# A graph attention kernel on one core: z and the sums of a step in one PSUM bank each, and leaky relu from a copy

**Profile.** The page is one execution under the profiler, slowest core; times in us unless marked ns, Lnnn a source line. Parts: engine busy times, 40 slices in busy tenths (PEclk is TensorE's granted clock), DMA queues, the critical chain, the costliest instruction groups (busy, mean ns, idle before and its releaser), DMA issues. The chain is left out here.

```text
span 2430.2 us, 69178 instructions
## 1 busy us (share of the span) xinstructions
PE 2257.5 (93%) x14421; PEld 1612.0 (66%) x14422; DVE 1453.8 (60%) x4173; ACT 1339.5 (55%) x3905; POOL 1716.2 (71%) x1914
## 2 busy tenths in 40 slices
PE   3968999989998999899989998999899989999978
PEld 2745666667766777677767666776677667767756
DVE  4734566656665656565656665665566655656677
ACT  2714555546654665565646554656565655565653
POOL 3777777777777777777777777777777777777301
PEclk9978999989999999999999999999999999999999
DMA  6244454445444545445545554454454444445217
GB/s 199 81 109 115 111 119 112 111 113 116 113 113 113 117 112 115 113 115 113 113 111 118 111 112 113 115 113 113 113 116 113 112 113 115 112 113 114 66 40 135
DMA packets 329535, 272.80 MB, mean 112 GB/s; under 512 B 182183, under 2 KB 300616, under 8 KB 328834
## 3 DMA queue, kind: packets, MB, share of 16 engines
q1 hardware_dynamic: 262734, 144.04, 26.6%
q0 software_dynamic: 60704, 120.20, 20.7%
q10 hardware_dynamic: 5652, 3.68, 0.5%
HBM read 256.21 MB, written 19.40 MB: 113 GB/s over the span
## 5 line engine op out<-in xcount | busy, mean ns | idle before, releaser
L780 POOL DMA_INDIRECT xl_g<-xl_table,src_tab x1708 | 1631.6, 955 | 522.9 <-issue 510.4
L850 PE MATMUL banks<-msg,onehot 128*128 128x177 f32 x3416 | 642.0, 330 | 31.0 <-DVE acc L967 22.6
L850 PEld LDWEIGHTS banks<-msg,onehot 128*128 128x128 f32 x3416 | 520.0, 191 | 201.3 <-issue 145.0
L900 ACT ACTIVATE relu<-banks 128x256 f32<-128x256 f32 x854 | 319.0, 382 | 568.7 <-PE banks L805 526.1
L888 ACT ACTIVATE distance<-iota_n,minus_slot 128x128 f32<-128x128 f32 x1708 | 540.9, 389 | 0.4
L805 PEld LDWEIGHTS banks<-ident,xl_g 128*128 128x128 f32 x3416 | 424.6, 195 | 163.5 <-issue 132.6
L805 PE MATMUL banks<-ident,xl_g 128*128 128x128 f32 x3416 | 507.6, 293 | 17.1 <-DMA xl_g<-xl_table,src_tab 17.0
L953 DVE TENSOR_SCALAR onehotT<-slot_bc,node_of 128x512 bf16<-128x512 bf16 x427 | 160.0, 375 | 553.0 <-DMA slot_bc<-slot_dram 523.5
L796 PE MATMUL banks<-onehotT,xr_parts 128*128 128x256 bf16 x2562 | 383.5, 279 | 58.5 <-issue 28.0
L987 DVE SCALAR_TENSOR_TENSOR uT<-banks,relu 128x256 f32<-128x256 f32 x854 | 328.3, 416 | 142.5 <-issue 124.0
L796 PEld LDWEIGHTS banks<-onehotT,xr_parts 128*128 x2562 | 246.0, 98 | 159.1 <-issue 93.7
(11 more groups left out here) (195 smaller groups left out, 1392.6 us busy)
## 6 DMA issues: line engine op xcount, KB each, us to landing
slot_bc<-slot_dram SPq DMA_DIRECT2D x427, 128.0 KB
xl_g<-xl_table,src_tab POOLq DMA_INDIRECT x1708
attrT<-in_attr_cols SPq DMA_DIRECT2D x854, 32.0 KB
rbf<-in_edge_attr SPq DMA_DIRECT2D x854, 32.0 KB
masks<-masks_dram SPq DMA_DIRECT2D x864, 12.1 KB
out<-in_x SPq DMA_DIRECT2D x16, 336.0 KB
out<-result POOLq DMA_DIRECT2D x6, 896.0 KB, 9.2
xl_table<-lr_sb SPq DMA_DIRECT2D x49, 64.0 KB, 1.5
```

The source lines that it names most:

```text
L780: pool.indirect_dma_start(out=xl_g[:, k % RING, t], out_offset=None, in_=xl_table, in_offset=bass.IndirectOffsetOnAxis(ap=src_tab[:, e:e + ...
L850: mm = nc.tensor.matmul(U_ps[h], onehot[:, j % 2, t], msg[:, j % 2, t], start=i == 0, stop=i == PT - 1)
L900: nc.scalar.activation(relu[:, h], z_ps[h], ACT.Relu, scale=1.0 - SLOPE).then_inc(relu_ready, 2 + h)
```

**Starting point.**

| what | value |
|---|---|
| time, median of 3 runs | 2433.46 us (2432.34 to 2439.15) |
| the profiled execution: its own time, its span | 2432.17 us, 2430.2 us |
| mean granted TensorE clock | 0.97 |
| busy share PE, PEld, DVE, ACT, POOL | 93%, 66%, 60%, 55%, 71% |
| xl_g gathers, POOL: count, mean of one | 1708, 955 ns |
| attrT matmuls, PE: records, busy in all, mean of one | 1708, 304.4 us, 433 ns |
| xl_g matmuls, PE | 3416, 507.6 us, 293 ns |
| sums (msg by onehot), PE | 3416, 642.0 us, 330 ns |
| relu from PSUM, ACT | 854, 319.0 us, 382 ns |
| uT, DVE | 854, 328.3 us, 416 ns |

**Reference program.**

```
h   = relu(layernorm(x));  xm = h @ W_n2m.T
xl  = xm @ Wl.T + bl;  xr = xm @ Wr.T + br          # [nodes, 128]
e   = edge_attr @ W_r2m.T @ We.T                    # [edges, 128], 32 attributes an edge
z   = xl[src] + xr[dst] + e
u   = leaky_relu(z, 0.2)
logits = einsum("ehd,hd->eh", u, att)               # a logit for each edge and head
p   = exp(logits - segment_max(logits, dst)[dst])
alpha = p / segment_sum(p, dst)[dst]
out = segment_sum(xl[src] * alpha, dst) + bias
x   = x + out @ W_m2n.T
# besides, a loop edge for each node whose attributes are the mean over its edges
```

**Modification.** Both pieces of z now lie side by side in one PSUM bank, and two banks are used in turn; the same holds for the sums. z is signalled once per step. The attributes of the two pieces lie beside each other on the same 32 partitions, so that one matmul of 512 columns replaces two of 256 columns on different partitions. ScalarE copies z to SBUF (one instruction of 512 columns in place of two of 256), and VectorE computes max(z, 0.2 z) from the copy, in place of 0.2 z from PSUM plus relu(0.8 z). The sums of a step are added to `acc` one turn later, and TensorE waits for the add of two steps before. The ring of slot rows shrinks from 8 to 4.

```diff
-SRING = 8
+SRING = 4
+SUM_LAG = LAG + 2
...
-        attrT = sb("attrT", [SPLIT * D_RBF, TRING, PIECE])
-        relu = sb("relu", [P, SPLIT, PIECE])
+        attrT = sb("attrT", [D_RBF, TRING, GROUP])
+        z_copy = sb("z_copy", [P, 2, GROUP])
...
-        z_ps = [banks[:, h, 0:PIECE] for h in range(SPLIT)]
+        z_ps = [banks[:, par] for par in (0, 1)]
...
-        U_ps = banks[:, 2, P:P + AGG], banks[:, 5, 0:AGG]
+        U_ps = [banks[:, 2 + 3 * par, 0:SPLIT * AGG].rearrange("p (h c) -> p h c", h=SPLIT) for par in (0, 1)]
...
-        first, last_turn = -2, STEPS + LAG + 1
+        first, last_turn = -2, STEPS + SUM_LAG
...
-        FORTH, BACK, ENDS, CHAIN, SPREAD, RAISE, TURN, SCALE, RESCALE = 1, 2, 3, 4, 5, 6, 7, 8, 9
+        FORTH, BACK, ENDS, CHAIN, SPREAD, RAISE, TURN, SCALE, RESCALE = 1, 2, 3, 4, 5, 6, 7, 8, 10
...
                     pe.wait_ge(ohT_ready, k + 1)
+                    if inside(k - 2, STEPS):
+                        pe.wait_ge(z_copied, k - 1)
                     for h in range(SPLIT):
-                        if inside(k - 1, STEPS):
-                            pe.wait_ge(u_ready, Z * (k - 1) + (2, Z)[h])
                         for part in range(PARTS):
-                            nc.tensor.matmul(z_ps[h], parts_of(xr_parts, w[h], part),
-                                             onehotT[:, n4, h * PIECE:(h + 1) * PIECE], start=part == 0, stop=False)
+                            nc.tensor.matmul(z[:, h * PIECE:(h + 1) * PIECE], parts_of(xr_parts, w[h], part),
+                                             onehotT[:, n4, h * PIECE:(h + 1) * PIECE],
+                                             start=h == 0 and part == 0, stop=False)
...
-                    for h in range(SPLIT):
-                        q = slice(h * D_RBF, (h + 1) * D_RBF)
-                        nc.tensor.matmul(z_ps[h], Wc[q], attrT[q, s % TRING], start=False, stop=False)
+                    nc.tensor.matmul(z, Wc[0:D_RBF], attrT[:, s % TRING], start=False, stop=False)
...
-                        mm.then_inc(z_done, 2 + h)
+                    mm.then_inc(z_done, 1)
...
+                    if inside(k - LAG - 2, STEPS):
+                        pe.wait_ge(added, TICK * (k - LAG - 1))
                     for h in range(SPLIT):
-                        if inside(k - LAG - 1, STEPS):
-                            pe.wait_ge(added, TICK * (k - LAG - 1) + (1, TICK)[h])
                         for i in range(PT):
...
-                            mm = nc.tensor.matmul(U_ps[h], onehot[:, j % 2, t], msg[:, j % 2, t],
+                            mm = nc.tensor.matmul(U_ps[j % 2][:, h], onehot[:, j % 2, t], msg[:, j % 2, t],
                                                   start=i == 0, stop=i == PT - 1)
...
-                    for h in range(SPLIT):
-                        act.wait_ge(z_done, Z * k + (2, Z)[h])
-                        if inside(k - 1, STEPS):
-                            act.wait_ge(u_ready, Z * (k - 1) + (2, Z)[h])
-                        nc.scalar.activation(relu[:, h], z_ps[h], ACT.Relu, scale=1.0 - SLOPE).then_inc(relu_ready, 2 + h)
+                    act.wait_ge(z_done, k + 1)
+                    if inside(k - 2, STEPS):
+                        act.wait_ge(u_ready, k - 1)
+                    nc.scalar.activation(z_copy[:, s % 2], z_ps[s % 2], ACT.Copy).then_inc(z_copied, 1)
...
-                a = k - LAG - 1
+                a = k - SUM_LAG
...
-                    for h in range(SPLIT):
-                        dve.wait_ge(relu_ready, Z * k + (2, Z)[h])
-                        if h == 0 and inside(k - 2, STEPS):
-                            dve.wait_ge(L_done, k - 1)
-                        nc.vector.scalar_tensor_tensor(out=uT[:, s % 2, h * PIECE:(h + 1) * PIECE], in0=z_ps[h],
-                                                       scalar=SLOPE, in1=relu[:, h], op0=ALU.mult, op1=ALU.add
-                                                       ).then_inc(u_ready, 2 + h)
+                    dve.wait_ge(z_copied, k + 1)
+                    if inside(k - 2, STEPS):
+                        dve.wait_ge(L_done, k - 1)
+                    z = z_copy[:, s % 2]
+                    nc.vector.scalar_tensor_tensor(out=uT[:, s % 2], in0=z, scalar=SLOPE, in1=z,
+                                                   op0=ALU.mult, op1=ALU.max).then_inc(u_ready, 1)
```

More of the change, by code:

```diff
@@ L705, in edge_loop @@
         FULL, GATHERED = SPLIT * 16, TILES * 16
-        (set_up, acc_zero, ohT_ready, node_saved, z_done, relu_ready, u_ready, L_done, dist_ready, oh_ready,
+        (set_up, acc_zero, ohT_ready, node_saved, z_done, z_copied, u_ready, L_done, dist_ready, oh_ready,
          attr_ready, msg_ready, agg_done, added, forth_done, run_done, ends_done, seq_ready, seq_half, seq_done,
@@ L709, in edge_loop @@
          last_ready, weight_ready, wT_done, spread_done, factor_ready, rescaled, x_set) = map(sem, (
-             "set_up", "acc_zero", "ohT_ready", "node_saved", "z_done", "relu_ready", "u_ready", "L_done",
+             "set_up", "acc_zero", "ohT_ready", "node_saved", "z_done", "z_copied", "u_ready", "L_done",
              "dist_ready", "oh_ready", "attr_ready", "msg_ready", "agg_done", "added", "forth_done", "run_done",
@@ L719, in edge_loop @@
         SET_UP, ACC_PARTS = 4, 7
-        TICK, Z = 3, 5
-        first, last_turn = -2, STEPS + LAG + 1
+        TICK = 3
+        first, last_turn = -2, STEPS + SUM_LAG
         looped = (4 * BATCH - 1, STEPS - 2)
-        FORTH, BACK, ENDS, CHAIN, SPREAD, RAISE, TURN, SCALE, RESCALE = 1, 2, 3, 4, 5, 6, 7, 8, 9
+        FORTH, BACK, ENDS, CHAIN, SPREAD, RAISE, TURN, SCALE, RESCALE = 1, 2, 3, 4, 5, 6, 7, 8, 10
         def batch_at(s, r, piece):
@@ L748, in _ @@
                     if inside(k - TRING, STEPS):
-                        sp.wait_ge(z_done, Z * (k - TRING + 1))
+                        sp.wait_ge(z_done, k - TRING + 1)
                         sp.sem_inc(z_seen, 1)
                     for h, e in enumerate(edges):
-                        sp.dma_start(attrT[h * D_RBF:(h + 1) * D_RBF, s % TRING], attr_cols[:, bass.DynSlice(e, PIECE)]
+                        sp.dma_start(attrT[:, s % TRING, h * PIECE:(h + 1) * PIECE], attr_cols[:, bass.DynSlice(e, PIECE)]
                                      ).then_inc(turned_in[s % TRING], 16)
@@ L790, in _ @@
                     w = entries(nc, mybir.EngineType.PE, win_tab, k, WINDOWS - 1)
+                    z = z_ps[s % 2]
                     pe.wait_ge(ohT_ready, k + 1)
+                    if inside(k - 2, STEPS):
+                        pe.wait_ge(z_copied, k - 1)
                     for h in range(SPLIT):
-                        if inside(k - 1, STEPS):
-                            pe.wait_ge(u_ready, Z * (k - 1) + (2, Z)[h])
                         for part in range(PARTS):
-                            nc.tensor.matmul(z_ps[h], parts_of(xr_parts, w[h], part),
-                                             onehotT[:, n4, h * PIECE:(h + 1) * PIECE], start=part == 0, stop=False)
+                            nc.tensor.matmul(z[:, h * PIECE:(h + 1) * PIECE], parts_of(xr_parts, w[h], part),
+                                             onehotT[:, n4, h * PIECE:(h + 1) * PIECE],
+                                             start=h == 0 and part == 0, stop=False)
                     pe.wait_ge(turned_in[s % TRING], (r * (UNROLL // TRING) + s // TRING + 1) * FULL)
-                    for h in range(SPLIT):
-                        q = slice(h * D_RBF, (h + 1) * D_RBF)
-                        nc.tensor.matmul(z_ps[h], Wc[q], attrT[q, s % TRING], start=False, stop=False)
+                    nc.tensor.matmul(z, Wc[0:D_RBF], attrT[:, s % TRING], start=False, stop=False)
                     pe.wait_ge(gathers[s % RING], (r * (UNROLL // RING) + s // RING + 1) * GATHERED)
@@ L804, in _ @@
                         for i in range(PT):
-                            mm = nc.tensor.matmul(z_ps[h][:, i::PT], xl_g[:, s % RING, i * SPLIT + h], ident[:],
-                                                  start=False, stop=i == PT - 1)
-                        mm.then_inc(z_done, 2 + h)
+                            mm = nc.tensor.matmul(z[:, h * PIECE + i:(h + 1) * PIECE:PT], xl_g[:, s % RING, i * SPLIT + h],
+                                                  ident[:], start=False, stop=h == SPLIT - 1 and i == PT - 1)
+                    mm.then_inc(z_done, 1)
                 b = batch_at(s, r, ENDS)
@@ L830, in _ @@
                     b, par = r * (UNROLL // BATCH) + (s - 1) // BATCH, (s - 1) // BATCH % 2
-                    pe.wait_ge(u_ready, Z * k)
+                    pe.wait_ge(u_ready, k)
                     if i == 0 and inside(b - 2, BATCHES):
@@ L844, in _ @@
                     pe.wait_ge(oh_ready, TICK * (k - LAG + 1))
+                    if inside(k - LAG - 2, STEPS):
+                        pe.wait_ge(added, TICK * (k - LAG - 1))
                     for h in range(SPLIT):
```

(24 more changed lines are left out.)

**Effect.** Slower: a run takes 2.6% more time than it did.

| kernel | time, median | ratio to before, 95% interval |
|---|---|---|
| before, in the same comparison | 2435.35 us | 1 |
| after | 2499.96 us (2495.57 to 2504.05) | 1.026 (1.0245 to 1.0275) |

The change costs 65 us: slower, on the side that was forecast (2483 us) and inside the range.

A forecast was written before the change was run, and what follows sets the result against it. GpSimd's gathers set the pace, with TensorE barely behind. About +100 us for the merged attrT matmul, less shorter waits, slack and drains, left +50 us: 2483 us, range 2428 to 2530.

The forecast's parts named there:

- TensorE has almost nothing to spare: Edge loop: GpSimd's four gathers allow a 5.04 us turn; TensorE, 4.35 us undisturbed, comes close through batch work, pauses and clock.
- The term of the attrT matmul: TensorE's edge loop: one 512-column matmul cannot overlap with its neighbours, +0.22 to +0.25 us a turn, about +100 us.
- The term of the pauses: Edge loop: waits on gathers (-11 us), uT (-8), sums (-10), GpSimd's slack and shorter drains (perhaps -20) offset the longer matmul.
- The sums a turn later: Sums run a bank ahead, but TensorE's awaited sum is still added in the same VectorE turn; sum waits fall 10 us.
- ScalarE's and VectorE's work to lie off the path: Edge loop: the change shortens work of these two engines, which lie off the path of GpSimd and TensorE; no size given.
- The strongest way to the other side: TensorE's pauses hide the longer matmul, it follows the gathers, lag shrinks from 16 to about 4 us: 2421 us; faster 0.17.

**Why the prediction was right.**

**The main cause.** The change merged two attrT matmuls of 256 columns, which ran at the same time on different rows of the array, into one of 512 columns. TensorE's step from the attrT matmul to the next group grew from 0.63 to 1.05 us in each of 427 turns. With this alone put into the kernel before (two matmuls on the same rows, nothing else changed) the time went to 2508.2 us, 3.0% up, against 2.6% for the whole change. The step was 1.05 us there too, so the loss is that of the overlap, and not of the width or of the bank. The Trainium skill, "TensorE: Matmul & The Clock Gate", Part 3 on packing small matmuls, says that matmuls on distinct groups of 32 rows run concurrently; the 0.63 us against 1.05 us agree. The Trainium skill's page "PSUM — Partial Sum Buffer", in the section "PSUM bank collisions raise a hardware error", adds that different row tiles must not access one PSUM bank at the same time. By it, putting both pieces of z into one bank gives the overlap up by necessity; no run here shows it, and overlapping in one bank was not tried.

**"TensorE has almost nothing to spare" was half right.** The prediction said that GpSimd's gathers allow a turn of 5.04 us and that TensorE comes close to that. It did come close, but not by work alone. TensorE's own work was 4.35 us and about 0.36 us of batch work a turn (a batch of 8 turns had 1.48 + 0.53 + 0.87 us of extra matmuls), 4.71 us in all; the rest up to the 5.09 us that a turn took were pauses, with a small share from a granted clock below full (0.97 on average, 0.977 in the kernel after). The pauses were slack that a longer turn could use up. They went with a wait of VectorE: between 250 and 2200 us it stood idle for 470.6 us in the kernel before until the slots' load was there. In the run with the overlap alone lost, where every wait was kept, that idle time fell to 22.2 us. So the pauses needed no cure by double banks: a longer turn covers them. The slack swallowed most of the new work: 0.42 us x 427 = 179 us were added, a turn grew by only 0.15 us, and 64 us remained. Why the slots' load arrived late by just that much was not isolated.

**The term of the attrT matmul was mis-sized.** The prediction put it at +0.22 to +0.25 us a turn; it measured 0.42. It took 0.9 us for 512 columns after removing a fill of 0.2 us, and set that against 0.63 us, which still held its own fill (and even that difference is 0.27 us, a little over the term). Taken the same way on both sides, the fill drops out, and what stays is 1.05 - 0.63 = 0.42 us for 256 columns more; of the 0.63 us this leaves 0.21 us, so the fill itself was well estimated.

**The term of the pauses was mis-sized in the other direction.** The prediction let 50 us come back from waits and slack; of 179 us, 115 did not reach the end. The two errors nearly cancel, and this is why 2483 us came close to 2500: the direction was foreseen for the right reason, the closeness is luck.

**The sums a turn later.** The prediction said that TensorE still waits for an add in the same turn of VectorE. With the sums put back as before the kernel took 2500.27 us, against 2499.96 us for the whole change: no difference.

**A second cost was not foreseen.** The prediction took ScalarE's and VectorE's work to lie off the path. VectorE's new uT reads both operands from SBUF, and a gather that begins while it runs is held: 51 of the 52 gathers that began within the first 0.09 us of a uT took 1.42 to 1.47 us in place of 0.94. The mean of 1708 gathers rose from 955 to 980 ns, which gave GpSimd 1673.6 - 1631.6 = 42 us more to do; some 32 us of it lie in gathers that began during a uT, the rest in gathers that began during other instructions of VectorE. With uT's first operand taken from PSUM the gathers were back at 955 to 957 ns. This cost is hidden in the measured outcome, since it lies beside the other and not behind it: with the gathers mended alone the kernel stayed at 2500.67 us (2.5% over before), with the overlap mended alone it fell only to 2469.82 us (1.5% over), with both mended it took 2427.32 us, 0.5% under the kernel before on its chip. Either bound alone keeps the kernel above the one before. The Trainium skill, "SBUF — State Buffer", section "Who interferes with whom", says that a VectorE instruction with two SBUF inputs contends with a GpSimd instruction that reads SBUF, and that the one that issues second is held until the first ends. The trace agrees on who is held: a gather that began 0.07 us after uT, with 0.62 us of it still ahead, grew by 0.49 us.

**The strongest way to the other side** was that pauses shrink until the longer matmul hides, giving 2421 us. The pauses did shrink: what a turn took beyond TensorE's own work fell from 5.09 - 4.71 = 0.38 us to 5.24 - 5.13 = 0.11 us. It was not enough, as the matmul cost nearly twice what was forecast. Nor would a hidden matmul have led there, since with the overlap given back the slower gathers alone held the kernel at 2469.82 us.

**What to carry to other kernels.**

Two small matmuls on different rows of the array, with a bank each, cost 0.63 us here, and 1.05 us on the same rows. Before merging them and their outputs to gain a second buffer, read the step from them to the next group and charge the columns that no longer overlap. Where two engines run at nearly the same pace, pauses of the slower one can be slack: work added to it is paid only beyond the slack (here 64 of 179 us), and mending one of two bounds shows only the distance to the next. Moving an operand of VectorE from PSUM to a copy in SBUF frees a bank, but where both its operands then lie in SBUF and GpSimd issues gathers all the time, the gathers pay for it (955 to 980 ns here).

**What the runs showed of the hardware.**

- Two float32 matmuls with 32 contracted rows and 256 columns and a bank each take 0.63 us to the next group on different rows and 1.05 us on the same rows; one of 512 columns takes 1.05 us too.
- GpSimd's indirect gather of 128 rows takes 0.94 us and 0.30 us to the next one at best; one that starts within the first 0.09 us of a VectorE instruction of 0.69 us with two float32 operands in SBUF took 1.42 to 1.47 us, 51 times of 52. The same instruction with one operand in PSUM takes 0.69 us as well and leaves the gathers alone (955 and 957 ns on average).
